# A whole-slab buffer for the transposed weights, the second product in one stretch, and no slab kept across passes

**Profile.** The page is one execution under the profiler, slowest core; times in us unless marked ns, Lnnn a source line. Parts: engine busy times, 40 slices in busy tenths (PEclk is TensorE's granted clock), DMA queues, the critical chain, the costliest instruction groups (busy, mean ns, idle before and its releaser), DMA issues.

```text
span 4296.9 us, 188933 instructions
## 1 busy us (share of the span) xinstructions
PE 4048.4 (94%) x87698; PEld 2292.4 (53%) x87698; DVE 3796.0 (88%) x2473; ACT 207.7 (5%) x656; POOL 6.6 (0%) x14
## 2 busy tenths in 40 slices
PE   3999999989999999799999998999999989999998
PEld 1555555555555555455555554555555545555554
DVE  4899999989999999699999998999999879999997
ACT  0000000000000000000000000000000000000000
POOL 0000000000000000000000000000000000000000
PEclk9999999999999999899999999999999999999999
DMA  8999999958999999389999994999999759999997
GB/s 286 375 419 417 419 418 417 419 206 351 419 418 418 419 417 419 146 351 418 419 417 419 418 400 163 414 418 419 418 418 419 310 206 411 419 418 417 419 417 289
DMA packets 193627, 1632.90 MB, mean 380 GB/s; under 512 B 23552, under 2 KB 36192, under 8 KB 89184
## 3 DMA queue, kind: packets, MB, share of 16 engines
q1 hardware_dynamic: 176304, 1616.98, 91.0%
q10 hardware_dynamic: 17200, 13.98, 1.4%
HBM read 1626.40 MB, written 4.47 MB: 380 GB/s over the span
## 4 chain that ended last, share of the span: by engine, by line
PE 92%; DVE 3%; issue 3%; ACT 2%; DMA 0%; POOL 0%; ACTq 0%; POOLq 0%; DVEq 0%
PE bank L534 36%; PE bank L559 33%; PE bank L573 15%; PE bank L546 5%; DVE wT L403 2%; PE bank L527 2%; ACT y_sb L332 2%; DVE fT L460 0%; DVE wT L449 0%; PE bank L505 0%; DMA slab<-f_scratch 0%; PE bank L611 0%; ACTq L318 0%; DVE sT L423 0%; DVE fT L417 0%
## 5 line engine op out<-in xcount | busy, mean ns | idle before, releaser
L403 DVE STREAM_TRANSPOSE wT<-slab 128x1536 f32<-128x1536 f32 (+2 forms) x2150 | 3629.7, 1748 | 186.6 <-PE bank L534 184.6
L534 PE MATMUL bank<-wT,fT 128*32 128x192 f32 (+1 forms) x34830 | 1776.3, 330 | 31.9 <-DVE fT L460 21.4
L534 PEld LDWEIGHTS bank<-wT,fT 128*32 128x32 f32 x34830 | 1128.5, 110 | 822.3 <-DVE wT L403 278.7
L559 PE MATMUL bank<-slab,sT 32*32 32x512 f32 x40960 | 1464.4, 598 | 13.9 <-issue 10.5
L559 PEld LDWEIGHTS bank<-slab,sT 32*32 32x32 f32 x40960 | 600.9, 103 | 620.3 <-issue 507.7
L573 PE MATMUL bank<-slab,sT 64*64 64x256 f32 (+1 forms) x10240 | 715.0, 398 | 0.0
L573 PEld LDWEIGHTS bank<-slab,sT 64*64 64x64 f32 x10240 | 416.7, 132 | 210.9 <-issue 131.7
L423 DVE STREAM_TRANSPOSE sT<-bank 128x384 f32<-128x384 f32 (+1 forms) x215 | 124.6, 580 | 217.9 <-PE bank L546 217.3
L546 PE MATMUL bank<-y_sb,fold_to 128*128 128x192 f32 (+1 forms) x860 | 197.0, 352 | 90.3 <-ACT y_sb L332 90.3
L332 ACT ACTIVATE y_sb<-bank 128x192 f32<-128x192 f32 (+1 forms) x215 | 71.0, 330 | 3608.5 <-PE bank L534 3608.5
L546 PEld LDWEIGHTS bank<-y_sb,fold_to 128*128 128x128 f32 x860 | 133.8, 189 | 170.8 <-ACT y_sb L332 170.8
(11 more groups left out here) (48 smaller groups left out, 58.7 us busy)
## 6 DMA issues: line engine op xcount, KB each, us to landing
slab<-w_pieces SPq DMA_DIRECT2D x808, 1536.0 KB, 12.7
slab<-w_left SPq DMA_DIRECT2D x202, 864.0 KB, 13.2
slab<-w_right SPq DMA_DIRECT2D x202, 768.0 KB, 14.5
x_rows<-xn_scratch ACTq DMA_DIRECT2D x202, 24.0 KB, 5.3
slab<-kept_pieces SPq DMA_DIRECT2D x4, 1024.0 KB, 25.6
slab<-xn_scratch ACTq DMA_DIRECT2D x3, 1024.0 KB, 12.7
f_scratch<-slab ACTq DMA_DIRECT2D x16, 81.0 KB, 1.9
slab<-f_scratch ACTq DMA_DIRECT2D x4, 324.0 KB, 5.4
```

Of the source, the lines that this page charges most:

```text
L403: nc.vector.transpose(to, of).then_inc(t_ready, 1)
L534: done = nc.tensor.matmul(y[k * B:(k + 1) * B], fT[:, block * B:(block + 1) * B], turned[:, i * rows:(i + 1) * rows], start=(0 < block < Q ...
L559: last = nc.tensor.matmul(g_bank[q][n * B:(n + 1) * B, :], sT[rows, at:at + B], piece_of(b, n)[rows, x * BANK:(x + 1) * BANK], start=first ...
```

**Starting point.**

| what | before |
|---|---|
| profiled execution, its own time | 4298.73 us |
| its span | 4296.9 us |
| TensorE matmul busy | 4048.4 us (94%) |
| VectorE busy | 3796.0 us (88%) |
| ScalarE busy | 207.7 us (5%) |
| mean granted TensorE clock | 0.991 |
| HBM read over the span | 1626.40 MB |

**Task.**

```python
def step(fy, _):
    r = flat_x - fy @ W_exp.T          # 32 x 8192, first product
    e = jnp.sqrt(jnp.sum(r * r))
    grad = -(r / e) @ W_exp            # 32 x 10368, second product
    return (fy - LR * grad, e)
flat_y, energies = jax.lax.scan(step, flat_y, None, length=NUM_ITERS)   # NUM_ITERS = 5, LR = 0.01
opt = flat_y.reshape(B, C_OUT, HP, HP)[:, :, P:-P, P:-P]
...
return x + opt + conv(v, Wbyp, 0)
```

**Patch.** The kept rows and the rotation go; every slab is loaded in each pass, and the 128-row rest, the end slab, is loaded last, into the buffer of the pass's parity. `wT` grows to a whole slab, so that a chunk waits only for the same chunk of the slab before. TensorE takes all 6 groups of the second product after chunk 0 of the first. `gT` moves from `wT` to the end slab's buffer, behind the end slab; the next pass's first slab is released by the second product of slab 41, and its second slab by the end of the gradient's way through that buffer. `fill` moves from ahead of the pass into the end of the pass before, with other numbers. In the diff, `load_piece`, `product2` and `product2_last` are as before but for the number of groups that they take.

```diff
--- before.py
+++ after.py
 XS = 6
 ROWS = XS * Q
 SLABS = DX // ROWS
-KEPT_ROWS = DX - SLABS * ROWS
-KEPT_XS = KEPT_ROWS // Q
+END_ROWS = DX - SLABS * ROWS
+END_XS = END_ROWS // Q
 QUARTER = DY // QUADS
 BLOCKS = QUARTER // Q
 BUFS = 2
 STEPS = SLABS + 1
-KEPT_STEP = 2
-LOADS = SLABS // BUFS - 1
-assert SLABS % 2 == 0 and KEPT_XS % 2 == 0
+assert STEPS % 2 == 1 and END_XS % 2 == 0
...
-SLOTS = 4
-SLOT_AT = [0, 9 * ROWS, 17 * ROWS, 26 * ROWS]
-SLOTS_END = 34 * ROWS
-FILL = [122, 0, 138, 0, 138]
+FILL = [159, 0, 0, 75, 0]
...
-        slabs = sb("slab", [P, (BUFS * XS + KEPT_XS) * QUARTER])
+        slabs = sb("slab", [P, BUFS * XS * QUARTER])
         slab = [slabs[:, i * XS * QUARTER:(i + 1) * XS * QUARTER] for i in range(BUFS)]
-        kept = slabs[:, BUFS * XS * QUARTER:]
         fT = sb("fT", [P, BLOCKS * B])
-        wT = sb("wT", [P, SLOTS_END])
+        wT = sb("wT", [P, BLOCKS * ROWS])
         x_rows = sb("x_rows", [P, BUFS, ROWS])
-        x_kept = sb("x_kept", [P, KEPT_ROWS])
         y_sb = sb("y_sb", [P, ROWS])
         sT = sb("sT", [P, XS * 2 * B])
         squares = sb("squares", [P, XS * 2 * B])
...
-        ident = wT[:, SLOTS_END - P:SLOTS_END]
-        gT = wT[:, SLOT_AT[2]:SLOT_AT[2] + QUADS * BANK]
-        gT_last = wT[:, SLOT_AT[2] + QUADS * BANK:SLOT_AT[2] + QUADS * BANK + 2 * HALVES[0]]
-        end_room = slab[0]
+        ident = wT[:, BLOCKS * ROWS - P:]
+        G_AT = END_XS * QUARTER
+        gT = [slab[b][:, G_AT:G_AT + QUADS * BANK] for b in range(BUFS)]
+        gT_last = [slab[b][:, G_AT + QUADS * BANK:G_AT + QUADS * BANK + 2 * HALVES[0]] for b in range(BUFS)]
+        end_room = slab[1]
...
+            def load_slab(s, S, b):
+                sp.wait_ge(main_done, S - 1)
                 for n in range(4):
                     load_piece(s, b, n)
-                sp.wait_ge(last_done, used)
+                sp.wait_ge(last_done, S - 1)
                 for n in range(4, PIECES):
                     load_piece(s, b, n)
             for p in range(PASSES):
-                for b in range(BUFS):
-                    load_slab((p * (SLABS - BUFS) + BUFS + b) % SLABS, b, p * STEPS + b + 1)
-                with sp.Fori(1, LOADS) as i:
-                    for b in range(BUFS):
-                        load_slab((i * BUFS + (p * (SLABS - BUFS) + BUFS + b)) % SLABS, b,
-                                  i * BUFS + (p * STEPS + BUFS + b))
+                first, b = p * STEPS, p % 2
+                if p > 0:
+                    load_slab(0, first, b)
+                    sp.wait_ge(main_done, first)
+                    for n in range(2):
+                        load_piece(1, 1 - b, n)
+                    sp.wait_ge(last_done, first)
+                    load_piece(1, 1 - b, 2)
+                    sp.wait_ge(g_moved, 2 * p)
+                    for n in range(3, PIECES):
+                        load_piece(1, 1 - b, n)
+                with sp.Fori(0, SLABS // 2 - 1) as i:
+                    for j in range(2):
+                        load_slab(i * 2 + (2 + j), i * 2 + (first + 2 + j), (b + j) % 2)
+                sp.wait_ge(main_done, first + SLABS - 1)
+                sp.wait_ge(last_done, first + SLABS - 1)
+                for n in range(PIECES):
+                    source = end_pieces[0, n] if n < 4 else (end_left, end_right)[n - 4][0]
+                    sp.dma_start(piece_of(b, n, END_XS), source).then_inc(landed[b][n], 16)
...
...
-            def turn(S, n, b, parity, loads, used=None):
+            def turn(S, n, b, loads, xs=XS, free=False):
                 piece = PIECE_OF[n]
                 if STARTS[piece] == CHUNK_AT[n] * Q:
-                    dve.wait_ge(kept_landed[piece] if b is None else landed[b][piece], loads * 16)
-                if used is None:
-                    used = S * CHUNKS + (n - SLOTS + 1)
-                if used is not False:
-                    dve.wait_ge(t_used, used)
-                slot = slot_of(n, parity)
-                xs, blocks = xs_of(b), CHUNK_AT[n + 1] - CHUNK_AT[n]
-                at = CHUNK_AT[n] - STARTS[piece] // Q
-                to = wT[:, SLOT_AT[slot]:SLOT_AT[slot] + xs * Q * blocks].rearrange("p (i x d) -> p x i d", x=xs, d=Q)
-                of = piece_of(b, piece).rearrange("p (x i a) -> p x i a", x=xs, a=Q)[:, :, at:at + blocks]
+                    dve.wait_ge(landed[b][piece], loads * 16)
+                if not free:
+                    dve.wait_ge(t_used, S * CHUNKS + (n + 1 - CHUNKS))
+                at, blocks = CHUNK_AT[n] - STARTS[piece] // Q, CHUNK_AT[n + 1] - CHUNK_AT[n]
+                to = chunk_of_wT(n, xs).rearrange("p (i x d) -> p x i d", x=xs, d=Q)
+                of = piece_of(b, piece, xs).rearrange("p (x i a) -> p x i a", x=xs, a=Q)[:, :, at:at + blocks]
                 nc.vector.transpose(to, of).then_inc(t_ready, 1)
-            for n in range(SLOTS):
-                turn(0, n, 0, 0, 1, used=False)
+            for n in range(EARLY):
+                turn(0, n, 0, 1, free=True)
...
-            def turn_s(S, b, parity):
-                cols = xs_of(b) * 2 * B
+            def turn_s(S, b, xs=XS):
+                cols = xs * 2 * B
                 dve.wait_ge(y_folded, S + 1)
-                nc.vector.transpose(sT[:, 0:cols], y_bank[parity][:, 0:cols]).then_inc(s_ready, 1)
-            def step(S, b, parity, loads, before):
-                turn(S, 0, b, parity, loads)
-                turn_s(S - 1, before, 1 - parity)
+                nc.vector.transpose(sT[:, 0:cols], y_bank[b][:, 0:cols]).then_inc(s_ready, 1)
+            def step(S, b, loads, xs=XS):
+                turn(S, 0, b, loads, xs)
+                turn_s(S - 1, 1 - b)
                 for n in range(1, CHUNKS):
-                    turn(S, n, b, parity, loads)
+                    turn(S, n, b, loads, xs)
             def pass_end(p):
-                last, final = p * STEPS + SLABS, p == PASSES - 1
-                used = (last + 1) * CHUNKS - 1
-                loads = loads_before(p + 1, 0)
-                if not final:
-                    turn(last + 1, 0, 0, 0, loads, used)
-                turn_s(last, 1, 0)
-                if not final:
-                    turn(last + 1, 1, 0, 0, loads, used + 1)
+                last, final, b = p * STEPS + SLABS, p == PASSES - 1, p % 2
+                after = last + 1
+                def turn_after(*chunks):
+                    if not final:
+                        for n in chunks:
+                            turn(after, n, 1 - b, after // 2 + 1)
+                turn_after(0)
+                turn_s(last, b, END_XS)
+                turn_after(1)
                 dve.wait_ge(squared, last + 1)
                 nc.vector.tensor_reduce(e_col[:, 0:1], energy[:, :], AXIS_X, ALU.add).then_inc(e_sum, 1)
+                turn_after(2, 3)
+                dve.wait_ge(main_done, last + 1)
+                for q in range(QUADS):
+                    nc.vector.transpose(gT[b][:, q * BANK:(q + 1) * BANK], g_bank[q][:, :]).then_inc(g_turned, 1)
+                dve.wait_ge(last_done, last + 1)
+                for h in range(2):
+                    nc.vector.transpose(gT_last[b][:, h * HALVES[0]:(h + 1) * HALVES[0]],
+                                        g_bank[4 + h][:, 0:HALVES[0]]).then_inc(g_turned, 1)
                 dve.wait_ge(e_root, p + 1)
                 nc.vector.reciprocal(e_col[:, 2:3], e_col[:, 1:2]).then_inc(e_step, 1)
                 dve.wait_ge(e_step, p * 2 + 1)
                 nc.vector.tensor_scalar(e_col[:, 3:4], e_col[:, 2:3], -LR, None, ALU.mult).then_inc(e_step, 1)
-                dve.wait_ge(main_done, last + 1)
-                for q in range(QUADS):
-                    nc.vector.transpose(gT[:, q * BANK:(q + 1) * BANK], g_bank[q][:, :]).then_inc(g_turned, 1)
-                dve.wait_ge(last_done, last + 1)
-                for h in range(2):
-                    nc.vector.transpose(gT_last[:, h * HALVES[0]:(h + 1) * HALVES[0]],
-                                        g_bank[4 + h][:, 0:HALVES[0]]).then_inc(g_turned, 1)
                 dve.wait_ge(e_step, p * 2 + 2)
...
                 step_f(0)
-                dve.wait_ge(g_moved, p * 2 + 2)
-                for piece in range(1, PIECES):
-                    if not final:
-                        for n in range(CHUNKS):
-                            if PIECE_OF[n] == piece:
-                                turn(last + 1, n, 0, 0, loads, False if piece == 1 else None)
-                    step_f(piece)
+                step_f(1)
+                turn_after(4, 5)
+                step_f(2)
+                turn_after(6, 7)
+                step_f(3)
+                turn_after(8)
+                step_f(4)
+                turn_after(9)
+                step_f(5)
+            for n in range(EARLY, CHUNKS):
+                turn(0, n, 0, 1, free=True)
             for p in range(PASSES):
-                S = p * STEPS
-                if p == 0:
```

(197 more changed lines are left out.)

23 lines of the change are left out of this document (5 added, 18 removed).

**Outcome.** The kernel now needs 2.2% less time.

The kernel now takes 4203.48 us (median of four runs, 4202.33 to 4205.46) against 4299.0 us before: a ratio of 0.9779, with an interval of 0.9762 to 0.9796. The prediction was 4248 us with a range of 4195 to 4295, so the direction is right, the time lies in the range, and the gain is 95 us where 51 were forecast. The profiled execution has a span of 4200.5 us.

The account below looks back on a forecast made before the run. Loads at 418 GB/s were taken to bound each step; 4100 us of bytes plus idle 52 at transitions, 56 at the start and 38 at the end gave 4246 of span, 4248 us on the runs' clock, range 4195 to 4295.

Parts of the forecast that it names:

- the step that failed: Inside a pass, loads at 418 GB/s set the pace: a 7.96 MB slab needs 19.05 us, hardly less is possible.
- The term of the sum that was mis-sized: Load time over the whole kernel: 1717.8 MB, including 84.9 MB added by the change, take 4100 us.
- The idle time of the DMA: Time without loads at the start, transitions and end: 56, 52 and 38 us, added to the time of the bytes.
- 56 us at the start: DMA idle at the kernel's start: 56 in place of 44 us, without the kept rows' load and with a longer fill.
- 52 at four transitions: DMA idle between passes: about 13 us each, some 4 before the first slab is released, the rest until its buffer frees.
- 38 at the end: DMA idle at the end of the kernel: 38 us, where the last 97 us held 34 before.
- The rival of the prediction: VectorE's nine transposes after the residual's, with TensorE's chunk, copy and fold: 19.4 us a step, 4310 us; slower had 0.08.

**Why the time fell, and by more than was predicted.**

**The main cause is the second product in one stretch:** TensorE takes it whole after the first chunk of the first product, where it took it in four parts between the chunks. With its four parts put back into the new kernel, it took 4264.99 us in place of 4203.48, each beside the old one at 4299 to 4300 us: 61 of the 95 us. The rest lies in the main at the transitions between passes. Before, TensorE's work bound each step (the work on one slab of the matrix) at 19.10 us. The prediction held instead that the loads did, since DMA showed a share of 1.01 and a slab at 418 GB/s takes 19.05 us, and that a step could hardly fall below this. This is the step that failed. With 9% fewer bytes to load the kernel before kept its step of 19.11 us and its time (4297.1 us), so TensorE set it and the loads followed at whatever rate that asked for. In one stretch the changes of tile shape between the two products fall from eight to three in a step, 0.14 us each on average, so TensorE could do a step in 18.38 us; then the loads are the limit, at 423 GB/s and 18.90 us. With 9% fewer bytes the new kernel reached 18.39 us a step and 4112.3 us in all. That the time still lay in the forecast range is in part luck: the rate that the prediction counted with was set by TensorE's step, and the loads' own rate happens to lie only 1% above it. The page "DMA: Bandwidth & Descriptors" of the Trainium skill, section "Measured (HBM→SBUF, 128 partitions, SWDGE, issued from GpSimd)", has 425 GB/s for 16 MB. This trace's 423 agrees, in a steady row of loads of 0.8 to 1.5 MB that were issued from SyncE.

**The term of the sum that was mis-sized** is the time of the bytes: 4100 us for 1717.8 MB at 419 GB/s, where at the 423 GB/s that were then reached the 1717.57 MB take 4060 us. That is 40 of the 44 us between the forecast of 4248 us and the result.

**The idle time of the DMA was nearly right as a whole.** Forecast were 56 us at the start, 52 at four transitions and 38 at the end, 146 in all; measured are 4200.5 - 4060 = 140. By the windows, at 423 GB/s, 42 lie in the first 160 us (241 and 380 GB/s in its halves) and 30 in the last 100 (296 GB/s), which leaves 68 for the transitions, 17 each in place of 13. The errors of the single terms cancel. At the same rate the 1632.9 MB before take 3860 us, so 437 us of the old span of 4296.9 were idle. The added 85 MB are 200 us at 423 GB/s, and the idle time fell by 297: 200 of these took in the added loads, and the other 97 are the gain.

**The transitions**, from the last copy of a pass to the first of the next, fell from 157 to 113 us in all four. Of these 44 us, some 18 are the fills, the empty waits that TensorE issues there: taking away the old ones alone shortened two transitions by 13.1 and 12.5 us, taking away the new one shortened its transition by 7.9. The fills were called a plain cost by their time; they are also what keeps the loops from fetching their instructions anew, and without the new one the kernel took 4593.2 us, with 333 packets of instructions in place of 81. So the fills can't be counted as a gain that the old kernel could have had. Without the old ones the old kernel took 4650.41 us. The rest is read from the traces and was not isolated. First the timeline of TensorE at the first transition, before:

```profile
896.22 6.57 PE L559 MATMUL bank<-slab,sT 32*32 32x512 f32 x192 [0.68 <-DVE sT L423]
...
907.78 1.15 PE L611 MATMUL bank<-wT,fold 32*32 32x512 f32 x32 [1.46 <-DVE wT L449]
...
909.99 0.35 PE L527 MATMUL bank<-x_rows,minus_fold 128*32 128x192 f32 x1 [0.41 <-DVE fT L460]
...
926.26 0.86 PE L534 MATMUL bank<-wT,fT 128*32 128x192 f32 x16 [0.28 <-DVE fT L460]
```

and after:

```profile
886.76 5.15 PE L546 MATMUL bank<-slab,sT 32*32 32x512 f32 x128 [0.54 <-DVE sT L408]
...
894.58 1.15 PE L596 MATMUL bank<-slab,fold 32*32 32x512 f32 x32 [0.26 <-DVE slab L433]
...
896.79 2.81 PE L523 MATMUL bank<-wT,fT 128*32 128x192 f32 x64 [0.41 <-DVE fT L448]
...
909.74 0.86 PE L523 MATMUL bank<-wT,fT 128*32 128x192 f32 x16 [0.89 <-DVE fT L448]
```

From the last second product to the gradient's move it is 11.6 us before and 7.8 after: the end slab has four groups and not six, and TensorE waits 0.26 us for the transposed gradient where it waited 1.46. The next pass's first product, from its first row to the start of its last, takes 16.3 us before and 13.0 after. VectorE is busy through all of that stretch in both kernels. Before, it turns eight chunks in it, and after six, as it turns two of them earlier, ahead of the gradient, in 3.42 us:

```profile
888.37 3.42 DVE L387 STREAM_TRANSPOSE wT<-slab 128x1536 f32<-128x1536 f32 x2
```

The fall from 11.6 to 7.8 us is in part a shift: the shorter step of 17.65 us for the 128 rows, which stood inside each pass, is gone from there. Between the kernel before and the new one with four parts, the five passes became 14.8 us longer and the transitions 47.2 us shorter.

**The rival of the prediction**, a loop through VectorE's nine transposes behind the residual's that needs 19.4 us a step, did not come: a step whose slab had landed took 18.38 us, so that sum of 19.4 counted too much. The large `wT` (a whole slab's transposed chunks) alone did not shorten a step (19.11 us with four parts), but the one stretch needs it: with four slots for chunks the same stretch made the kernel before take 5046.32 us, since VectorE stood still for 4.35 us a step and TensorE then waited for one chunk after another.

**What to carry to other kernels.**

A DMA share near 1 and an even rate do not say that the loads are the limit when the step's own length gives the same rate; look at what the consumer waits for. Here 184.6 of the 186.6 us that VectorE stood idle ahead of its transposes were ended by TensorE before the change, which spoke against the loads; a run with fewer bytes settles it. Where TensorE alternates between matrix multiplications of different tile shapes, count the changes, and give the buffer between the engines the size that one long stretch needs. Empty instructions ahead of a loop may be there for the loop's place: here taking them out made the kernels 350 to 390 us slower, so try their number again when code ahead of the loop changes.

**What the runs showed of the hardware.**

With five changes of tile shape fewer (between 128x32, 32x32 and 64x64) a step of TensorE was 0.72 us shorter, about 0.14 us for each. Removing 150 empty waits ahead of the code of the last two passes made the kernel 390 us slower, with 333 instruction packets in place of 81, "issue" stalls of over 5 us, and the granted clock at 0.50 (1.2 GHz) after one of them. And the DMA share stood at 1.01 both at 418 GB/s, where the loads were not the limit, and at 423 GB/s, where they were.
